# Attention on one core: squaring the next batch's first quad ahead of scaling its V on DVE

### What does this kernel compute?

```python
def _L0_attn_ref(tokens, Wq, Wkv, Wout):
    q = split_heads(tokens @ Wq, HEADS)
    kv = split_heads(tokens @ Wkv, HEADS)
    k, v = (kv[..., :DK], kv[..., DK:])
    q, k, v = (l2norm(q), l2norm(k), l2norm(v))
    sim = jnp.einsum('bhid,bhjd->bhij', q, k)
    attn = jnp.square(jax.nn.relu(sim))
    out = jnp.einsum('bhij,bhjd->bhid', attn, v)
    out = tanh_norm(out)
    b, h, n, d = out.shape
    out = out.transpose(0, 2, 1, 3).reshape(b, n, h * d)
    return out @ Wout
...
x = x + _L0_attn_ref(_layernorm(x, axis=-1), L0_attn_Wq, L0_attn_Wkv, L0_attn_Wout)
```

### Which lines change?

In DVE's slot b, the first half of the next batch's V was scaled ahead of `attend(4 * b + 3)`, which squares the first quad of batch b + 1. Now it is scaled behind that.

```diff
@@ -654,11 +654,11 @@
                 if old:
                     scale_ob(b - 2, 3, m2)
                 attend(4 * b + 2)
-                if nxt:
-                    scale_v(b + 1, 0)
                 if b == LAST:
                     ahead.inverse_deviations(link, ahead.of_ffn, 0, 2 * TPC, ahead.ln_f_ready)
                 attend(4 * b + 3)
+                if nxt:
+                    scale_v(b + 1, 0)
                 if old:
                     residual(b - 2, m1)
                 if b == LAST - 1:
```

### What did one profiled run look like?

How to read it: one execution, slowest core, us unless ns; L and a number is a source line. 1 busy time by engine, 2 the same in 40 slices (tenths; PEclk the granted TensorE clock), 3 DMA queues, 4 the chain that set the end, 5 groups by cost and what they waited for, 6 DMA issues and landing times. The chain is left out here.

```text
span 436.4 us, 6840 instructions
## 1 busy us (share of the span) xinstructions
PE 364.0 (83%) x2403; PEld 219.4 (50%) x2403; DVE 281.7 (65%) x652; ACT 236.1 (54%) x418; POOL 181.3 (42%) x342
## 2 busy tenths in 40 slices
PE   7689799799999999999789988887957554899940
PEld 3344445347475664746346656354623332588830
DVE  4876364675758848575775674779887897244424
ACT  3758566475848667593445352888754612133310
POOL 3002615517355372878543310320009204777760
PEclk9959889699999999999889999999995685999995
DMA  8400000000000000000000000550000000355436
GB/s 231 106 2 1 2 0 2 1 2 2 0 2 2 2 0 2 2 2 0 2 2 0 1 2 0 146 214 1 2 20 35 0 29 27 78 152 152 118 125 206
DMA packets 18035, 18.18 MB, mean 42 GB/s; under 512 B 2937, under 2 KB 14234, under 8 KB 17746
## 3 DMA queue, kind: packets, MB, share of 16 engines
q1 hardware_dynamic: 14930, 12.95, 10.1%
q0 software_dynamic: 1440, 2.96, 2.5%
q10 hardware_dynamic: 1632, 1.84, 1.2%
HBM read 12.18 MB, written 5.67 MB: 41 GB/s over the span
## 5 line engine op out<-in xcount | busy, mean ns | idle before, releaser
L617 DVE TENSOR_TENSOR at_attn<-at_sim,at_attn 128x1024 f32<-128x1024 f32 x64 | 75.3, 1217 | 21.5 <-ACT at_attn L465 21.4
L465 ACT ACTIVATE at_attn<-at_sim 128x1024 f32<-128x1024 f32 x64 | 62.2, 1026 | 44.5 <-PE at_sim L242 44.2
L259 PE MATMUL at_av<-at_attn,at_v_raw 128*64 128x256 f32 x512 | 69.5, 418 | 0.0
L767 POOL TENSOR_TENSOR at_osq<-at_ob 128x512 f32<-128x512 f32 x32 | 34.3, 1075 | 77.4 <-ACT at_ob L473 76.8
L242 PE MATMUL at_sim<-at_q,at_k 32*128 32x256 f32 x512 | 47.4, 433 | 11.7 <-DVE at_attn L617 9.8
L259 PEld LDWEIGHTS at_av<-at_attn,at_v_raw 128*64 128x64 f32 x512 | 36.8, 149 | 28.2 <-issue 16.2
L242 PEld LDWEIGHTS at_sim<-at_q,at_k 32*128 32x128 f32 x512 | 28.2, 197 | 28.9 <-DVE at_attn L617 15.9
L608 DVE TENSOR_TENSOR at_v_raw<-at_v_raw,at_key_factor 128x1024 f32<-128x1024 f32 x16 | 20.7, 1302 | 33.5 <-POOL at_key_factor L787 33.5
L2039 ACT ACTIVATE mo_hT<-mo_h,mo_b 128x320 f32<-128x320 f32 x32 | 16.6, 527 | 36.7 <-PE mo_h L2007 36.5
L208 PE MATMUL at_misc<-at_w_kv,at_xnT 128*128 128x512 f32 x64 | 34.0, 631 | 0.7 <-ACT at_sq_v L443 0.6
L279 PE MATMUL at_misc<-at_w_out,at_ob 128*128 128x128 f32 x256 | 30.1, 276 | 0.0
(11 more groups left out here) (303 smaller groups left out, 675.9 us busy)
## 6 DMA issues: line engine op xcount, KB each, us to landing
mo_w<-in_L_ffn_w SPq DMA_DIRECT2D x16, 256.0 KB, 3.0
mo_answers<-mo_zero SPq DMA_DIRECT2D x2, 1024.0 KB, 8.9
mo_got<-mo_answers SPq DMA_DIRECT2D x6, 256.0 KB, 4.3
mo_rows<-ro_rows SPq DMA_DIRECT2D x4, 288.0 KB, 2.1
at_w_kv<-in_L_attn_Wkv ACTq DMA_DIRECT2D x1, 640.0 KB, 4.8
x_res<-in_L_attn_tokens SPq DMA_DIRECT2D x2, 256.0 KB, 6.2
at_w_out<-in_L_attn_Wout SPq DMA_DIRECT2D x1, 512.0 KB, 9.1
mo_b<-in_L_ffn_b SPq DMA_DIRECT2D x1, 512.0 KB, 4.6
```

The source lines that it names most:

```text
L259: last = mm(av[e * DV:(e + 1) * DV, half * T:(half + 1) * T], v_raw[b % 2][:, j, h * DV:(h + 1) * DV], attn[(2 * Q + half) % 4][:, e, j, : ...
L465: nc.scalar.activation(attn[n % 4][:, :, :, :].rearrange("p e j t -> p e (j t)"), sim[half][:, :, :], ACT.Relu).then_inc(relu_ready, 1)
L617: v.tensor_tensor(r, sim[half][:, :, :], r, ALU.mult).then_inc(attn_ready, 1)
L767: g.tensor_tensor(osq[b % 2][:, 2 * n:2 * n + 2, :], o, o, ALU.mult).then_inc(osq_ready, 1)
```

### What were the times without the change?

| | |
|---|---|
| time, median of 3 runs | 438.35 us (437.19 to 440.02) |
| profiled execution, own time | 438.22 us |
| its span | 436.4 us |
| busy: PE, DVE, ACT, POOL | 364.0, 281.7, 236.1, 181.3 us |
| `square`, L617, DVE | 64 of 1217 ns, 75.3 us; idle before it 21.5 us, 21.4 of that to ACT's Relu |
| `scale_v`, L608, DVE | 16 of 1302 ns, 20.7 us; idle before it 33.5 us, all to POOL's key factor |
| `scores`, L242, PE | 47.4 us; idle before it 11.7 us, 9.8 of that to DVE's squares |
| `values`, L259, PE | 69.5 us; idle before it 0.0 us |

### Did it help?

New time over old: 0.9718, so faster.

The kernel took 424.81 us (median of 10 runs, 423.71 to 426.32) against 438.54 us before (median of 10 runs, 432.72 to 440.02): 13.7 us less by these medians. The ratio is 0.9718, with a 95% interval of 0.9681 to 0.9755; it rests on fast runs alone and so leaves out four of the ten before, of 439.61 to 440.02 us, which puts the gain at about 12.3 us (10.7 to 13.9). The profiled execution took 423.94 us, with a span of 421.9 us (before: 438.22 and 436.4).

What follows compares the result with a forecast made beforehand. It took the kernel around the change as bound by a round of TensorE scores, ScalarE Relu and DVE squares. Gains of 5.5, 4.5, 1 (four middle steps) and 2 us sum to 13 us, giving 425.5 us, range 421 to 432.

Steps and rivals of the forecast that it cites:

- the Relu is already there: At all seven batch-to-batch steps, the next square's Relu is ready while DVE waits for the key factor; the square fills idle time.
- The first step: From the first batch to the next: scores no longer wait, value products start earlier and run in short form; gain 5.5 us.
- The second step: Second batch-to-batch step: TensorE's 2.63 us wait ends, then it is held by the previous batch's factors; gain 4.5 us.
- The middle steps: Steps three to six: TensorE barely waits for DVE and will stand before the factor transposes; gain 0.25 us each, 1 in all.
- The last step: Last batch-to-batch step: TensorE waited 1.94 us, products took 2.70; DVE statistics before the next square eat part; gain 2 us.
- The clock's share: The part of the 13 us gain that hangs on TensorE's clock: about 6 us, what the prediction knew least.
- The way to slower: TensorE waits before value products and drops clock at four middle steps too, 2.5 us each: 442 us; slower had chance 0.03.
- That all of the sum reaches the end: Nothing behind attention changes, so all of the 13 us gained at the steps should reach the kernel's end.

### Why was the prediction right in its sum, and where its terms missed?

**The main cause.** The kernel became 13.7 us faster by the medians (438.54 to 424.81 us; 12.3 us by the ratio) because DVE no longer makes the first quad's squares of the next batch behind the scaling of V and its wait for the key factor. Before, TensorE stood still for those squares 1.95, 2.63 and 1.94 us at the first, second and last step and then ran at the lower clock: the granted clock was 0.50 from 52 to 58 us, where the value products of the first step took 3.68 us in place of 1.95. By the distance from each of GpSimd's key factors to the next (at the last step, to its norms), the first step became 6.10 us shorter, the second 4.82, the last 2.87 and the four middle ones 0.21 each. With the new order at the first two steps alone the kernel took 428.72 us against 437.65 beside it.

**What was wrong in the mechanism.** The prediction said that at each of the seven steps the Relu is already there while DVE waits for the key factor, so that the square goes into idle time. That holds at the first two steps only, where the Relu was done 1.68 and 2.35 us before DVE began to scale. At the other five its first half was done only 0.06 to 0.27 us before. There DVE stays idle as long as it did, 4.76 us before and 4.73 after at the third step, and only waits for the Relu in place of the key factor; the new order saves no more than the scaling, 1.2 us, in front of the squares. The forecast was hardly harmed, since each step's term was taken from what TensorE waited for and not from DVE's idle time.

**The first step** was priced at 5.5 us, from the value products starting once V was scaled and at full speed (the times that the prediction gives for their end, 52.1 in place of 57.80, would make it 5.7). They did: they began 1.77 us behind the start of the key factor's instruction in place of 5.86, and took 1.95 us in place of 3.68. The step gave 6.10 us, 0.6 more than its term; the V projection behind the products, 1.98 us in place of 2.34, is part of that.

**The second step** was priced at 4.5 us, with TensorE held by the factor transposes. It waited there 0.99 us for GpSimd, and the step gave 4.82 us.

**The middle steps** were priced at 0.25 us each because there TensorE fills the time with an output projection and would then stand before the factor transposes. It does, 0.73 us at the fourth step, and each step is 0.21 us shorter. With the new order at those four alone the ratio was 1.0009 (0.9984 to 1.0034): too little to measure.

**The last step** is the term that was mis-sized: 2 us were forecast, 2.87 came in the profiled execution. The prediction counted the wait of 1.94 us and the products of 2.70, less something for statistics that DVE makes ahead of the next square. What it left out is that the scores behind the wait had been slow too: they took 2.02 us before and 1.13 after. The parts are 1.38 us of waiting, 0.89 of scores and 0.75 of products. The statistics did hold the next square, by about 0.6 us (it began 1.69 us behind its Relu's start, in place of 1.05 before). How much this step gives hangs on the clock: with the new order at it alone, one of that kernel's longer executions showed the same waits of 0.56 and 0.43 us, but the products took 3.33 us, and the step became only 1.57 us shorter. The total of that kernel did not settle the size, since its executions lay between 430.38 and 438.84 us.

**The clock's share** was put at about 6 of 13 us and called the least known. It was tested by itself: with the old order kept, and TensorE given useless matmuls in its idle time at the first, second and last step, the kernel took 430.89 us against 437.65, and the three steps became 3.04, 2.54 and 1.65 us shorter, 7.2 us of the 13.8 that the new order gave at them in the trace. So the reordering pays about half in a clock that no longer fell, as measured, and, by subtraction, about half in waits that ended. The Trainium skill says in "TensorE: Matmul & The Clock Gate", Part 1, that the low clock is the default and activity lifts it; the granted clock here, 0.80 between 43 and 60 us before and 1.00 with the useless matmuls in the gap, agrees.

**The way to slower**, that TensorE would stand before the value products for a V scaled later and drop to the lower clock at the middle steps too, did not come about. TensorE did not wait for V at the fourth step and waited 0.44 us at the second, and the granted clock was 1.00 from 43 to 200 us.

**That all of the sum reaches the end** held roughly: the steps give 14.6 us in the two traces, the medians differ by 13.7 and the ratio says 12.3 (10.7 to 13.9). It can't be read off two single traces: the profiled execution after was already 2.69 us early ahead of the first changed instruction, and lost 2.8 us behind attention, where, among others, one pair of matmuls took 1.92 us in place of 1.02. The first can't come from the order, since nothing is changed ahead of it; for the second no run shows a cause, but the stretch behind attention varies by 3.7 us among six traces. The terms of the prediction together were 1.6 us smaller than the steps in the traces (0.6, 0.3 and 0.9 too small at the first, second and last step, 0.2 too large in the middle); that the totals came nearer to its 13 us than the steps did is luck.

### What carries over to other kernels?

Where an in-order engine waits for a late input, look at what stands behind that wait in its queue and who waits for it: work whose inputs are ready and that another engine needs belongs in front. Check at every repetition that these inputs are there: here they were early at two of seven steps, and at the others just in time. Price each place by itself, since seven equal edits here gave 6.10, 4.82, four times 0.21 and 2.87 us; they differ by what else TensorE has to do in the meantime (from the third step on an output projection, which also makes the Relu late). When a gap on TensorE closes, price the matmuls behind it at the high clock as well: here that was about half of the gain.

### What did the runs show of the hardware that was not expected?

The granted clock fell behind short waits of TensorE. At the first step, where it had worked and then waited 1.95 us and, 0.70 us of scores later, 0.43 us, the clock was 0.50 from 52 to 58 us; at the last step, behind 1.94 and 0.43 us of waiting, the value products took 2.70 us in place of 1.95. At the last step even waits of 0.56 and 0.43 us, behind a TensorE that had been busy, were followed by the low level in one execution (3.33 us for the products) and not in another (1.95 us). Matmuls on zeros whose results nobody reads held the clock at 1.00 from 43 to 60 us, and at these three gaps they alone made the kernel 6.8 us faster.
